# Inverse square roots of single columns as tensor_scalar operations, in the two scans of a decoder layer

**Profiler page.** The page is one execution under the profiler, slowest core; times in us unless marked ns, Lnnn a source line. Parts: engine busy times, 40 slices in busy tenths (PEclk is TensorE's granted clock), DMA queues, the critical chain, the costliest instruction groups (busy, mean ns, idle before and its releaser), DMA issues. The chain is left out here.

```text
span 4575.4 us, 72562 instructions
## 1 busy us (share of the span) xinstructions
PE 4119.9 (90%) x26456; PEld 3062.0 (67%) x26456; DVE 3193.2 (70%) x6928; ACT 1655.0 (36%) x3487; POOL 1006.2 (22%) x597
## 2 busy tenths in 40 slices
PE   6999999997898989889858888888898799999999
PEld 5776767664666666666547666666576577778777
DVE  5888888875588888887765746647646576666664
ACT  3333334332333333333325726627446321111111
POOL 1333333333144444444510000000000100000000
PEclk9999999998899999999979999999999899999999
DMA  2110111102001101101034143243242210000000
GB/s 104 36 41 24 40 37 41 38 22 102 17 30 45 43 32 50 43 32 43 30 141 118 48 139 105 64 143 93 70 144 67 91 60 28 28 28 31 28 31 19
DMA packets 144918, 265.90 MB, mean 58 GB/s; under 512 B 25140, under 2 KB 31288, under 8 KB 144568
## 3 DMA queue, kind: packets, MB, share of 16 engines
q1 hardware_dynamic: 144568, 261.27, 17.2%
HBM read 164.58 MB, written 88.08 MB: 55 GB/s over the span
## 5 line engine op out<-in xcount | busy, mean ns | idle before, releaser
L1774 DVE TENSOR_REDUCE xa_mn<-xa_s 128x1 f32<-128x896 f32 (+7 forms) x512 | 373.4, 752 | 135.6 <-PE xa_s L1869 134.5
L1689 ACT ACTIVATE xa_src<-xa_s,xa_mn 128x896 f32<-128x896 f32 (+7 forms) x512 | 378.2, 741 | 229.7 <-DVE xa_mn L1774 228.3
L1875 PE MATMUL xa_gen<-xa_ident,xa_src 128*128 128x128 f32 x2304 | 310.6, 278 | 53.2 <-ACT xa_pT L1698 26.2
L72 PE MATMUL ff_wb<-ff_w_hi,ff_st_hi 128*128 128x512 f32 x768 | 323.1, 421 | 10.1 <-DVE ff_parts L2380 10.1
L1636 POOL TENSOR_TENSOR xa_res<-xa_res,xa_bor 128x512 f32<-128x512 f32 x32 | 40.8, 1280 | 1248.2 <-DMA xa_res<-after_mamba_dram 1248.2
L73 PE MATMUL ff_wb<-ff_w_hi,ff_st_lo 128*128 128x512 f32 x768 | 310.2, 404 | 0.0
L74 PE MATMUL ff_wb<-ff_w_lo,ff_st_hi 128*128 128x512 f32 x768 | 309.6, 403 | 0.0
L1875 PEld LDWEIGHTS xa_gen<-xa_ident,xa_src 128*128 128x128 f32 x2304 | 251.5, 143 | 75.1 <-ACT xa_src L1689 59.6
L1217 PE MATMUL mb_ib<-mb_wc,mb_yT 128*128 128x512 f32 x512 | 267.8, 672 | 1.8 <-DVE mb_y L988 1.0
L2148 POOL TENSOR_TENSOR ff_mixed<-ff_at,ff_rw 128x1024 f32<-128x1024 f32 x32 | 61.0, 1906 | 872.2 <-DVE ff_at L2408 872.2
L1217 PE MATMUL mf_ib<-mf_wc,mf_yT 128*128 128x512 f32 x512 | 248.1, 630 | 1.8 <-DVE mf_y L988 1.0
(11 more groups left out here) (514 smaller groups left out, 11421.6 us busy)
## 6 DMA issues: line engine op xcount, KB each, us to landing
xa_qa<-xa_q_dram SPq DMA_DIRECT2D x384, 64.0 KB, 2.0
xa_q_dram<-xa_kq SPq DMA_DIRECT2D x32, 512.0 KB, 2.8
xa_k_dram<-xa_kq SPq DMA_DIRECT2D x32, 512.0 KB, 2.8
xa_ka<-xa_k_dram SPq DMA_DIRECT2D x192, 64.0 KB, 2.0
xa_st<-xa_k_dram SPq DMA_DIRECT2D x192, 64.0 KB, 2.0
mf_xg<-in_x_dram SPq DMA_DIRECT2D x16, 512.0 KB, 5.3
turned_dram<-mf_xt_hi SPq DMA_DIRECT2D x16, 512.0 KB, 2.6
turned_dram<-mf_xt_lo SPq DMA_DIRECT2D x16, 512.0 KB, 3.9
```

The lines of the kernel that those rows point to most:

```text
L72: nc.tensor.matmul(out, w_hi, x_hi, start=first, stop=False)
L1689: a_.activation(pq[:, hh, 0:w], s1[g, i, hh][:, 0:w], ACT.Exp, scale=-1.0, bias=mn[:, i % 2, hh:hh + 1], accum_out=sums[:, i // QT, i % QT ...
L1774: v_.tensor_reduce(mn[:, i % 2, hh:hh + 1], s1[g, i, hh][:, 0:(i + 1) * P], AX.X, ALU.min).then_inc(mx_ready.sem, 1)
L1875: last = tr(ps[:, n * P:(n + 1) * P], pq[:, hh, j * P:(j + 1) * P], ident[:])
```

**Timings so far.**

| what | value |
|---|---|
| time, median of 3 runs | 4575.61 us (4574.5 to 4576.97) |
| span of the profiled execution | 4575.4 us |
| whole span, busy | TensorE 4119.9 us, VectorE 3193.2 us, ScalarE 1655.0 us, GpSimd 1006.2 us |
| forward scan, 100 to 1150 us, busy | TensorE 992.00, VectorE 832.46, ScalarE 395.75, GpSimd 359.66 us; granted clock 0.97 |
| backward scan, 1270 to 2330 us, busy | TensorE 940.94, VectorE 850.36, ScalarE 368.67, GpSimd 511.05 us; granted clock 0.94 |
| one unstalled inverse root of the backward layer norm | first operation starts at 1709.44 us, the operation that uses the result at 1711.57 us: 2.13 us for eleven operations |
| two operations of it in a row | start at 1744.37 and 1744.57 us, the first lasts 0.16 us |

**Computes.**

```python
xn = (x - mean(x)) / sqrt(var(x) + 1e-5)              # layer norm of the input, per row
def _mamba2(x, ...):                                  # once forward, once on the flipped sequence
    z, xBC, dt = split(x @ in_proj_w.T)
    xBC = silu(causal_conv(xBC) + conv_b)             # 4 taps
    h = h * dA_t + (dt_t * x_t) * B_t;  y_t = h @ C_t # over 1024 steps
    y = (y + D * x) * silu(z)
    y = y * rsqrt(mean(y * y, axis=-1) + 1e-5) * rms_w
    return y @ out_proj_w.T
h = x + concat(fwd, bwd) @ proj_w.T + proj_b
out = (h - mean(h)) * rsqrt(var(h) + 1e-5) * ln_w + ln_b
```

**Patch.** A second form of the inverse root is added. It folds the factor -0.5 into its first operation, so that v is negative, moves the seed constant accordingly, and writes each Newton step as two `tensor_scalar` operations whose scalars are columns (one value for each row) in place of one `tensor_tensor` and two `scalar_tensor_tensor`. Three callers in the scans take it: the gated norm of each block in both passes, the layer norm of each block in the backward pass, and the norm of the input in the forward pass, where the two blocks of a group, one chain of two columns before, become two chains of one column, issued in turns over the same counter. The old form stays in use outside the scans.

```diff
--- before.py
+++ after.py
@@ -22,6 +22,7 @@
 EPS = 1e-5
 NEG = -1.0e30
 RSQRT_SEED = float(0x5F3759DF)
+HALF_SEED = RSQRT_SEED - 0.5 * (2**31 + 2**23)
 
 
 class Signal:
@@ -232,6 +233,24 @@
         yield
         step.after()
         step(nc.vector.scalar_tensor_tensor(out, a, 1.5, out, ALU.add, ALU.mult))
+        yield
+    step.after()
+
+
+def rsqrt_rows(nc, step, out, v, a, x, scale, eps):
+
+
+    step(nc.vector.tensor_scalar(v, x, -0.5 * scale, -0.5 * eps, ALU.mult, ALU.add))
+    yield
+    step.after()
+    step(nc.vector.tensor_scalar(out.bitcast(I32), v.bitcast(I32), -0.5, HALF_SEED, ALU.mult, ALU.add))
+    yield
+    for _ in range(3):
+        step.after()
+        step(nc.vector.tensor_scalar(a, out, out, v, ALU.mult, ALU.mult))
+        yield
+        step.after()
+        step(nc.vector.tensor_scalar(out, a, 1.5, out, ALU.add, ALU.mult))
         yield
     step.after()
 
@@ -845,7 +864,12 @@
                     last = v_.bn_aggr(mv[:, i + t, :], stat[:, t, :])
                 step(last)
                 step.after()
-                finish(rsqrt_chain(nc, step, xr[:, tiles], mv[:, tiles, 1], gtmp[:, 0, :], gtmp[:, 1, :], 1.0, EPS))
+                chains = [rsqrt_rows(nc, step, xr[:, i + t:i + t + 1], gtmp[:, 0, t:t + 1], gtmp[:, 1, t:t + 1], mv[:, i + t, 1:2], 1.0, EPS)
+                          for t in range(GT)]
+                for _ in zip(*chains):
+                    pass
+                for c in chains:
+                    finish(c)
                 v_.scalar_tensor_tensor(xm[:, tiles], mv[:, tiles, 0], -1.0, xr[:, tiles], ALU.mult, ALU.mult)
                 for t in range(GT):
                     last = v_.tensor_scalar(xg[:, t, :], xg[:, t, :], mv[:, i + t, 0:1], xr[:, i + t:i + t + 1], ALU.subtract, ALU.mult)
@@ -1015,7 +1039,7 @@
                 def scale(c):
                     i = c % 2
                     wait(dve, ssq_ready, c)
-                    return rsqrt_chain(nc, step, ry[:, i:i + 1], ssq[:, i:i + 1], ytmp[:, 0:1], ytmp[:, 1:2], 1.0 / DI, EPS)
+                    return rsqrt_rows(nc, step, ry[:, i:i + 1], ytmp[:, 0:1], ytmp[:, 1:2], ssq[:, i:i + 1], 1.0 / DI, EPS)
 
                 chain = scale(n) if n >= 0 else iter(())
                 c = n + 2
@@ -1044,7 +1068,7 @@
                 step.after()
                 step(v_.bn_aggr(hmv[:], hstat[:]))
                 step.after()
-                finish(rsqrt_chain(nc, step, hr[:], hmv[:, 1:2], htmp[:, 0:1], htmp[:, 1:2], 1.0, EPS))
+                finish(rsqrt_rows(nc, step, hr[:], htmp[:, 0:1], htmp[:, 1:2], hmv[:, 1:2], 1.0, EPS))
                 v_.tensor_scalar(h, h, hmv[:, 0:1], hr[:, 0:1], ALU.subtract, ALU.mult).then_inc(n_ready.sem, 1)
 
             run({"split": split, "consts": consts, "norm": norm, "xT": turn_in, "halo": halo, "steps": steps, "front": front, "taps": taps_back, "silu": silu, "mixed": mixed,
```

**Effect.** The kernel needs nearly the same time, 0.22% less.

The kernel takes 4565.1 us (median of 10 runs, 4561.64 to 4569.16) against 4575.98 us before (10 runs): the ratio is 0.9978 with a 95% interval of 0.9969 to 0.9986, or 6 to 14 us less. The span of the profiled execution went from 4575.4 to 4564.4 us.

The account below looks back on a forecast made before the run. VectorE was taken to bound half of each two-block group of the backward scan: 37 us of stall plus 3 to 6 us, about half counting (20 us), less 5 us of waits; 4575.6 - 15 = 4560.6, predicted 4561 us, range 4543 to 4577.

Parts of the forecast that it names:

- What bounds the scan: Backward scan: VectorE sets the end once per two-block group (TensorE loses 70.3 us); in the other half VectorE waits 73.8 us.
- The price of an operation: Inverse root chain: single-column tensor_scalar at 205 ns with one scalar column, 270 with two; eight operations about 2.0 against 2.13 us.
- the streaming: Share taken off tensor_scalar times of 284 ns (64 columns) and 547 ns (512) to estimate 205 and 270 for one column.
- The stall that would be gone: Backward chain between the decay products: two-column operations stall 74 us while GpSimd works; half counted as gone, 37 us.
- The part on the path: Backward scan: about half of the saving falls in the half-group where VectorE leads, 20 us.
- new waits: Backward scan: waits on ScalarE that VectorE will run into, 5 us taken from the gain.
- The forward scan: Forward scan: TensorE busy 992 of 1050 us, so no gain; norm chains about 2 us longer per group before stalls.
- The other side: Scalar columns cost 100 ns more in six operations, which still stall; norm adds 16 x 3 us: 4590 us; slower 0.08.

**Why the prediction was near, and which of its steps failed.**

**The outcome.** 15 us less was predicted (4561 us, range 4543 to 4577); 10.9 us less was measured (4575.98 to 4565.1 us; ratio 0.9978, 0.9969 to 0.9986). The direction held, the time lies in the range, and 15 us lies just outside the interval of the difference, 6 to 14 us.

**The main cause.** In each block of the backward scan VectorE gets from the first decay product to the output of the block 0.60 us sooner (18.1 us in 30 blocks), and by the traces this shortens the scan where TensorE waits for VectorE, behind odd blocks. Two gains and one loss make the 0.60 us. The inverse root between the decay products is no longer held up behind GpSimd (its busy time fell from 130.8 to 55.3 us), which is worth about 0.5 us. It has eight operations instead of eleven. And its operations are dearer, 214 and 263 ns instead of 159, which takes back all but 0.08 us of what the smaller number saves. Neither gain is the cause alone: eight operations that still stall gave 4566.17 us against 4578.74, ratio 0.997; eleven dearer ones that never stall 4574.01 us, ratio 0.9991 (0.9983 to 1.0). That the change in this chain carries everything is shown: with the new form there alone the kernel took 4565.3 us, ratio 0.9968; everywhere but there 4577.49 us, ratio 0.9998. With odd blocks of this chain alone it took 4568.1 us against 4577.85, the backward scan 11.7 us shorter; with even blocks alone 4571.13 us, the scan 2.1 us shorter. Those two lengths come from one trace each, and the two times, with overlapping intervals, do not confirm the difference.

**What bounds the scan: right.** The prediction said that VectorE leads in one half of a group and is absorbed by waiting in the other. TensorE's idle time in the backward scan fell from 106.1 to 93.1 us while its busy time stayed; and with the new form in even blocks alone, 5.0 of the 7.1 us saved there were spent in VectorE's next wait for TensorE.

**The price of an operation: right.** Estimated were 205 ns with one scalar column and 270 with two, and 2.0 us for the chain; measured 214, 263 to 273, and 2.05 us. How the streaming was taken off is not said: going from 284 to 205 ns takes 1.2 ns for each of 64 columns, going from 547 to 270 takes 0.5 ns for each of 512, and no row before shows why they differ, so the closeness of the two is partly luck. That eight for eleven with dearer scalars is worth only 0.1 us in an undisturbed chain held too: the layer norm and the input norm with the new form gave nothing.

**The stall that would be gone: mis-sized by two.** The prediction counted 74 us of stall in the backward scan and took half of it as gone, 37 us. It was about 16 (18.1 us less the 0.08 us a block that the shorter chain gives). Of 75.5 us that left the chain, 32.1 went into the next decay product, which reads two tensors too and waits for the same GpSimd operation, 18.7 into waits for ScalarE's exponentials, and 6.3 into waits before the output. A kernel with eleven operations in this chain, none with two column operands, agrees with the size: its operations cost 0.50 us a block more than before and its blocks got 0.03 us longer (254.1 us in 30 blocks against 253.1), which leaves 0.47 us for the stall. So it took 4574.01 us, ratio 0.9991 (0.9983 to 1.0).

**The part on the path: sized too low, which made up for it by luck.** Half of 40 us less 5 us for new waits gave 15. In fact the stretches of odd blocks gave 10.3 us, and the scan was 14.2 us shorter. The rest is partly the even blocks, 2.1 us alone, and partly GpSimd, which gets the output of an odd block sooner and is sooner out of the way of the convolution taps: their busy time fell from 215.3 to 204.6 us, of which 3.8 us lie behind odd blocks (89.6 to 85.8 in the stretches from the output of an odd block to that of the next even one), where VectorE leads. Another 2 us are matmuls that ran at a higher granted clock: the 496 output matmuls of the scan were busy 260.4 us before and 258.3 after. These links were read from the traces and not tested by a run of their own.

**The forward scan: right.** Nothing was expected and nothing came (934.8 to 936.4 us), though its chain lost 56.9 us of busy time; 26.4 us of that became waiting for ScalarE and 12.3 us for TensorE.

**The other side did not come.** It needed 100 ns more in each operation than estimated and the stalls still there. The prices were off by at most 9 ns, and no operation of the new form lasted over 277 ns. Its sum does not add up as written: 16 times 3 us are 48, and the 4590 us named are 14 above the time before, without a word on what takes up the rest.

**What it did not see.** The gain can be had in another way. Eight operations with two column operands keep the stall (up to 2159 ns), but take 0.40 us less than eleven, and gave 4566.17 us, ratio 0.997. Their gain lies wholly behind the last decay product, where two operations are left instead of five (31.7 us against 48.1 in 30 blocks). The estimate weighed the number of operations only together with the dearer scalar columns, where the one all but cancels the other, and so took the number for worthless. Between two forms that both never stall, three operations more cost 0.62 us a block and 10.6 us of the backward scan (1024.4 against 1035.0 us). The Trainium skill's page VectorE: DVE Perf Modes, section Rules for kernel authors, advises for chained operations to keep their count low. These runs agree in the chain between the decay products (1024.4 us of scan with eight row operations, 1035.0 with eleven); in the layer norm, where eight operations with more scalar columns replaced eleven without, the chain got 0.08 us shorter and the time did not change.

**What to carry to other kernels.**

A stall on an operation is not worth its own length: ask what stands behind it on the same engine and needs the same thing. Here three quarters of the time that left the chain went into the operations and waits between its links, and the honest number is the length of the whole stretch, not the busy time of a group. When a chain of tiny operations is rewritten, add up the number and the price of each separately (here 154, 160, 214 and 273 ns by the kind of its operands), and look in which part of the period the engine leads, since in the traces 9.8 us saved in the stretches of odd blocks shortened the scan by 11.7 us, and 7.3 us saved in those of even blocks by 2.1. Two changes made at once, here the kind and the number of the operations, are told apart by the two kernels that make one of them each.

**What the runs showed of the hardware.**

- A scalar column costs about 60 ns each on VectorE: a single-column tensor_scalar takes 154 ns with constants, 214 with one scalar column and 273 with two. Woven between other operations the last takes 261 or 264 ns in the median, and 273 in a row. A scalar_tensor_tensor takes 159 ns without a scalar column and 215 with one.
- A tensor_scalar with constants alone can be held up too: on 128x2 it averaged 852 ns in the input norm before (up to 1882), and on 128x1 it never took over 155 ns there after. The next operation of the same chain, also on 128x2, never took over 171 ns, so that the width alone decides is not shown.
- TensorE's granted clock fell in a gap. In the trace before, behind a gap of 5.25 us (ended at 1764.49 us) it stood at 0.50, the lower of its two levels (1.2 GHz), until 1769 us, and eight output matmuls took 5.14 us. Behind a gap of 0.67 us eight of them (from 1730.61 us) took 3.70 us at a granted clock of 1.00. The mean clock of the backward scan was 0.94. So a shorter wait can give back a little more than itself: all 496 output matmuls of the scan were busy 260.4, 261.4 and 260.9 us in the kernels with eleven operations in this chain, and 258.3, 258.4 and 255.7 us in those with eight. How much of this comes from the shorter gaps was not tested.
